# Attention heads 0 and 1 in turns of four blocks, their masks shared by two engines: a masked graph-attention kernel on one core

## The chip, the cores and the metric

The kernel runs on one core of one Trainium2 chip. The metric is the device time of one execution in microseconds (us), the median of several runs. Engines are named TensorE (PE in rows; PEld is its weight load), VectorE (DVE), ScalarE (ACT), GpSimd (POOL) and SyncE (SP), the queue that issues DMAs.

## The reference, cut to what matters

x is 2048 x 256 and adj 2048 x 2048 (int32). Layer 0 is masked attention with 8 heads of width 32, layer 1 a masked cosine attention with one head. Every value is float32.

```
q = x1.reshape(n, 8, 32).transpose(1, 0, 2) * 32 ** -0.5
k, vv = x2, v in the same form
scores = where(adj > 0, einsum('hnd,hmd->hnm', q, k), -9e15)
out0 = einsum('hnm,hmd->hnd', softmax(scores), vv)      # 8 heads, 2048 x 2048 each
x = layernorm(x + out0)
Wh = x @ W.T
sim = Wh @ Wh.T / (norms * norms.T + 1e-8), masked by adj and the diagonal
x = layernorm(x + softmax(sim) @ Wh)
```

## The kernel before, in words

Layer 0 handles one block at a time: one head and 256 query rows (two tiles of 128). A head has 8 blocks, and 8 heads make 64 blocks, one per **step**. In step k TensorE adds up the output of block k-1 (V0 to V3, matmuls on `pt` and `raw_v`), turns the exponentials of block k by transposes (T0 to T7, L528), and fills the scores of blocks k+1 and k+2 (S, L509). VectorE adds the mask to a unit of 1024 scores and takes the running minimum (L929; a block has four units, M0 to M3). ScalarE takes the exponential of a whole tile (L753). ScalarE and VectorE share the copies of the turned tiles to `pt` (L761, L958). In even steps the outputs of two blocks are taken from PSUM by ScalarE (`o_part`, L767), turned, and finished on VectorE: L964, L969 and L972, the last a product of two SBUF operands that writes `attn`.

The order in which each engine does this within a step is written by hand:

```python
    PE_ORDER = "V0 V1 V2 V3 S12 T0 T1 T2 S13 T3 T4 F T5 P S20 T6 T7 S21"
    ACT_ORDER = "C0 C1 O0 C2 C3 C4 C5 E0 C6 C7 E1"
    DVE_ORDER = "M0 M1 C1 M2 M3 F0 P0 C5 C6 C7"
```

Each head is **prepared**: q and k are loaded (`raw_q`, `raw_k`), GpSimd splits them into a high and a low part (`parts`), TensorE turns each of two halves (P), VectorE casts a half into `stage` (P0, L951), and SyncE replicates the half with eight DMAs into `q_hl` and `k_hl` (L327). The second half's cast waits until the first half's eight DMAs have landed. Heads 1 to 7 are prepared in steps 2 and 4 of the head ahead of them. Head 0 is prepared ahead of all steps: GpSimd splits four quarters (`split_first`, L383 and L386), and TensorE and VectorE take turns on them.

Each of the 16 **masks** (one row tile of adj, 128 x 2048 int32, made into a bf16 mask that holds 0 or a large negative number) stays in SBUF for all heads. Masks 0 to 3 are made by VectorE (L937), masks 4 to 15 by GpSimd (L391). Rows of adj come through two buffers, `adj_in`, so each load waits for the mask two before it. Block i of head 0 needs masks 2i and 2i+1, in steps -1 to 7 of the scoring: the scores of block s are masked in step s-1. Layer 1 (from 580 us on) is the same in both kernels.

Of the kernel before, what the change touches and what calls it, by code (L numbers as in the profile page):

```python
# [53 lines left out]
def build(nc, x, adj, x2, v, W, out):  # L54
# [36 lines left out]
    PRE = [("prep", i) for i in range(4)] + [("qk", 0, c) for c in range(SU)] + [("qk", 1, 0), ("qk", 1, 1)]
    PRE += [("qk", 1, 2), ("qk", 1, 3), ("qk", 2, 0), ("qk", 2, 1)]
    BODY_UNITS = [u for k in range(1, BODY + 1) for u in units_of(k)]
    assert len(PRE) % 2 == 0 and len(BODY_UNITS) % 2 == 0

    def exists(u):
        return LOOPS * BODY + u[1] < STEPS if u[0] == "qk" else u[0] == "fin" or u[1] < NB
    LAST_UNITS = [u for u in BODY_UNITS if exists(u) and u != ("fin", BODY)] + [("fin", BODY)]

    def unit(hp, key):  # L100

        units = LAST_UNITS if isinstance(hp, int) and hp == LOOPS else BODY_UNITS
        i = units.index(key)
        return i % 2, hp * len(BODY_UNITS) + (len(PRE) + i)

    def mask_unit(hp, kk, c):

        if kk == 2 and c < 2:
            return c, hp * len(BODY_UNITS) + (len(PRE) - 2 + c)
        return unit(hp, ("qk", kk, c))  # L110
# [1044 lines left out]
```

## Time and profile before

| what | value |
|---|---|
| median of 3 runs | 835.79 us (834.6 to 836.84) |
| profiled execution: its own time | 836.39 us |
| its span, first to last instruction | 834.6 us |
| TensorE, VectorE, ScalarE, GpSimd busy | 91%, 72%, 72%, 25% of the span |
| mean granted TensorE clock | 0.971 of full speed |

Busy time is that of instructions that compute; an idle time is put down to what ended it. A row of the trace in order of time reads: start in us, duration in us, engine, line, operation, what it writes and reads, its shape, how many instructions were merged, and in brackets the idle time before it and what released it.

### The profile page before, as it was taken

What the parts mean: (1) busy time and instruction counts of PE and PEld (TensorE: products, weight loads), DVE (VectorE), ACT (ScalarE), POOL (GpSimd) and SP (SyncE); (2) the same over time, 40 slices, a digit from 0 to 9 for tenths busy, and PEclk for the clock granted to TensorE, in tenths of its full rate; (3) what the DMA queues carried; (4) which work ended last, traced back from release to release, by engine and by line L of the source; (5) the groups of instructions that cost most, each with busy time, mean ns of one, the idle gap of its engine ahead of it and who ended that gap; (6) DMA issues with size and microseconds to landing.
All of it is one profiled execution on the core that took longest, in us unless ns stands there. A gap on an engine that the chain in (4) does not pass through costs nothing. (4 is left out here: it accounts for less than half of the span.)

```text
span 834.6 us, 16710 instructions
## 1 busy us (share of the span) xinstructions
PE 760.3 (91%) x6404; PEld 597.5 (72%) x6404; DVE 597.7 (72%) x1046; ACT 602.3 (72%) x918; POOL 205.6 (25%) x202
## 2 busy tenths in 40 slices
PE   3657579999999999999999999999869999999995
PEld 3445457777787777777877777777448888888885
DVE  3745458989988989989989988997554364464644
ACT  0534547899989989989989988998496646566561
POOL 5399990200200200200200200043732212122120
PEclk9988979999999999999999999999999999999998
DMA  8643655231230240240331331000000000000000
GB/s 232 159 147 106 188 166 130 39 75 22 34 87 13 33 96 4 37 92 12 40 81 22 39 71 33 1 2 1 1 1 1 1 1 26 2 26 1 26 1 26
DMA packets 61757, 43.27 MB, mean 52 GB/s; under 512 B 51696, under 2 KB 56048, under 8 KB 59632
## 3 DMA queue, kind: packets, MB, share of 16 engines
q1 hardware_dynamic: 61680, 42.22, 21.4%
q8 instruction: 52, 0.85, 0.4%
q14 instruction: 25, 0.20, 0.1%
HBM read 25.43 MB, written 2.10 MB: 33 GB/s over the span
## 5 line engine op out<-in xcount | busy, mean ns | idle before, releaser
L528 PE MATMUL turn_ps<-ident,prob 128*128 128x128 f32 x2048 | 265.3, 276 | 0.1
L761 ACT COPY pt<-turn_ps 128x512 f32<-128x512 f32 x360 | 194.2, 603 | 97.4 <-PE turn_ps L528 96.1
L528 PEld LDWEIGHTS turn_ps<-ident,prob 128*128 128x128 f32 x2048 | 241.8, 143 | 27.5 <-issue 1.8
L753 ACT ACTIVATE prob<-prob,neg_max 128x2048 f32<-128x2048 f32 x128 | 257.5, 2020 | 5.3 <-DVE neg_max L929 5.3
L509 PE MATMUL score_ps<-k_hl,q_hl 128*128 128x512 f32 x512 | 188.9, 451 | 32.3 <-DVE neg_max L929 22.4
L929 DVE CUSTOM_DVE_ANT_0 prob<-score_ps,mask,neg_max 128x1024 f32<-128x1024 f32 x128 | 164.3, 1284 | 32.3 <-PE score_ps L509 18.2
L929 DVE CUSTOM_DVE_ANT_0 prob<-score_ps,mask 128x1024 f32<-128x1024 f32 x128 | 155.7, 1216 | 36.1 <-POOL mask L391 32.5
L580 PE MATMUL o_ps<-pt,raw_v 128*32 128x256 f32 x2048 | 127.6, 390 | 0.3 <-DVE pt L958 0.3
L509 PEld LDWEIGHTS score_ps<-k_hl,q_hl 128*128 128x128 f32 x512 | 79.0, 195 | 66.6 <-DVE neg_max L929 50.8
L958 DVE COPY pt<-turn_ps 128x512 f32<-128x512 f32 x152 | 98.7, 684 | 17.7 <-PE turn_ps L528 15.3
L1079 DVE TENSOR_TENSOR prob<-score_ps,prob 128x512 f32<-128x512 f32 x64 | 44.0, 688 | 83.6 <-PE score_ps L708 83.2
L580 PEld LDWEIGHTS o_ps<-pt,raw_v 128*32 128x32 f32 x2048 | 60.8, 111 | 58.8 <-issue 27.4
L705 PE MATMUL score_ps<-w_hl 128*128 128x512 f32 x384 | 102.1, 402 | 0.7 <-DVE norm_bc L1057 0.7
L391 POOL TENSOR_SCALAR mask<-adj_in 128x2048 bf16<-128x2048 int32 x12 | 85.0, 7083 | 17.1 <-DMA adj_in<-in_adj 16.2
L725 PE MATMUL turn_ps<-wn_hl,e_hl 128*128 128x258 f32 x576 | 84.7, 292 | 1.8 <-DVE e_hl L1086 1.8
L882 ACT ACTIVATE prob<-prob 128x512 f32<-128x512 f32 x64 | 40.2, 629 | 62.2 <-DVE prob L1079 62.2
L406 POOL TENSOR_SCALAR parts<-raw_q 128x256 fp32r<-128x256 f32 x14 | 5.7, 404 | 318.9 <-DMA raw_v<-in_v 318.8
L471 POOL TENSOR_SCALAR e_hl<-prob 128x512 fp32r<-128x512 f32 x64 | 40.1, 626 | 168.5 <-PE o_ps L725 111.2
L705 PEld LDWEIGHTS score_ps<-w_hl 128*128 128x128 f32 x384 | 69.4, 193 | 12.6 <-DVE norm_bc L1057 0.9
L725 PEld LDWEIGHTS turn_ps<-wn_hl,e_hl 128*128 128x128 f32 x576 | 73.2, 189 | 2.3 <-issue 2.3
L871 ACT ACTIVATE prob<-norm_bc,eps,norm_col 128x512 f32<-128x512 f32 x64 | 51.2, 801 | 0.0
L1086 DVE TENSOR_TENSOR e_hl<-prob,e_hl 128x512 fp32r<-128x512 f32 x64 | 43.7, 683 | 6.9 <-POOL e_hl L471 6.9
(95 smaller groups left out, 547.0 us busy)
## 6 DMA issues: line engine op xcount, KB each, us to landing
adj_in<-in_adj SPq DMA_DIRECT2D x16, 1024.0 KB, 5.0
q_hl<-stage SPq DMA_DIRECT2D x56, 128.0 KB, 2.4
k_hl<-stage SPq DMA_DIRECT2D x56, 128.0 KB, 2.4
raw_q<-in_x SPq DMA_DIRECT2D x8, 256.0 KB, 3.6
raw_k<-in_x SPq DMA_DIRECT2D x8, 256.0 KB, 5.1
raw_v<-in_v SPq DMA_DIRECT2D x8, 256.0 KB, 5.4
x_raw<-in_x SPq DMA_DIRECT2D x1, 2048.0 KB, 8.2
out<-attn SPq DMA_DIRECT2D x3, 512.0 KB, 2.9
```

Source lines behind the costliest of these rows:

```text
L391: nc.gpsimd.tensor_scalar(mask[:, t, :], adj_in[t % 2][:], 0.0, MASKED, ALU.is_le, ALU.mult)\
L509: mm = pe.matmul(score_ps[:, slot, i * 512:(i + 1) * 512], q_hl[b][:, t * P:(t + 1) * P], k_hl[b][:, c0:c0 + 512], start=True, stop=True)
L528: mm = pe.transpose(turn_ps[bank_of(k, u)][:, j * P:(j + 1) * P], prob[:, (k % 2) * QT + i, (g * TG + j) * P:(g * TG + j + 1) * P], ident[:])
L580: mm = pe.matmul(o_ps[HD * q:HD * q + HD, k % 2, :], raw[b][2][:, j, :], pt[:, j, :], start=(g == 0 and k % 2 == 0), stop=(g == PVG - 1), ...
L705: pe.matmul(sim_bank(t), w_hl[:, a, kt, keys], w_hl[:, q, kt, bass.ds(blk * CC, CC)], start=(m == 0), stop=False, skip_group_check=True)
L725: mm = pe.matmul(wh_bank[i][:, 0:D + 2], e_hl[:, a, t % ESLOTS, i * P:(i + 1) * P], wn_hl[:, w, tk, :], start=(tk == 0 and m == 0), stop=( ...
L753: nc.scalar.activation(prob[:, slot, :], prob[:, slot, :], ACT.Exp, bias=neg_max[:, r, 1:2], scale=-1.0, accum_out=row_sum[:, r:r + 1]).th ...
L761: nc.scalar.copy(pt[:, g * TG:(g + 1) * TG, i * P:(i + 1) * P], turn_ps[bank_of(k, u)][:].rearrange("p (a b) -> p a b", a=TG)).then_inc(ac ...
L871: nc.scalar.activation(slot1(t), norm_bc[:, bass.ds((b + t // NT) * CC, CC)], ACT.Ln, bias=eps[:, 0:1], scale=norm_col[:, tk:tk + 1]).then ...
L929: nc.vector.tensor_tensor_reduce(out=prob[:, (kk % 2) * QT + i, h * CH:(h + 1) * CH], in0=score_ps[:, slot, :], in1=mask[:, t, h * CH:(h + ...
L958: nc.vector.tensor_copy(pt[:, g * TG:(g + 1) * TG, i * P:(i + 1) * P], turn_ps[bank_of(k, u)][:].rearrange("p (a b) -> p a b", a=TG)).then ...
L1079: nc.vector.tensor_tensor(slot1(t), sim_bank(t), slot1(t), ALU.mult).then_inc(sim_scaled, 1)
```

## The change

Heads 0 and 1 now alternate: blocks 0 to 3 of head 0, blocks 0 to 3 of head 1, blocks 4 to 7 of head 0, blocks 4 to 7 of head 1; then head after head as before. So head 1 is prepared in steps 0 and 1, and head 2 in steps 11 and 12 (`PREP_STEPS`). The masks are shared out anew: VectorE makes 0 to 4, mask 6 at the end of step 1 and mask 15 at the end of step 9; GpSimd makes 5, 7 and 8 to 14. The rows of adj for tiles 0 to 7 go through four buffers, two of them in the memory of `attn`. Head 0's preparation is done in four parts with both copies of a half at a time: ScalarE makes three high parts and VectorE three low parts, GpSimd the fourth; ScalarE takes k and the far half of q from PSUM. The load of k of head 0 is issued on ScalarE's queue. From head 2 on, q and k of a head are loaded as soon as the buffer is split, and v later. The loops over pairs of heads become one loop over steps, with the three `turn_ps` banks in one rotation.

```diff
+    BLOCKS = [(h, i) for h, i0 in ((0, 0), (1, 0), (0, 4), (1, 4)) for i in range(i0, i0 + 4)]
+    BLOCKS += [(h, i) for h in range(2, HEADS) for i in range(NB)]
...
+    PREP_STEPS = {1: (0, 1), 2: (11, 12)}
+    PREP_STEPS.update({h: (FIRST_STEP[h] - NB + 2, FIRST_STEP[h] - NB + 4) for h in range(3, HEADS)})
+    PREPS = {k: (h, i) for h, ks in PREP_STEPS.items() for i, k in enumerate(ks)}
...
-    PREP_STEPS = (2, 4)
...
+    UNITS = [("qk", 0, c) for c in range(SU)] + [("qk", 1, c) for c in range(SU)] + [("prep", 0), ("qk", 2, 0), ("qk", 2, 1)]
+    UNITS += [u for k in range(1, STEPS) for u in units_of(k)] + [("fin", STEPS)]
...
-        NEAR = 2 * QT
...
+        DVE_MASKS = (0, 1, 2, 3, 4, 6, 15)
+        POOL_MASKS = tuple(t for t in range(NT) if t not in DVE_MASKS)
...
+        adj_buffers = [adj_in[0][:], adj_in[1][:]]
+        adj_buffers += [attn[:, h * (NT // 2):(h + 1) * (NT // 2), :].bitcast(I32).rearrange("p a d -> p (a d)") for h in range(2)]
+        def adj_buffer(t):
+            return t % 4 if t < 8 else t % 2
...
+        def first_part(i):
+            half = slice((i // 2) * (NT // 2), (i // 2 + 1) * (NT // 2))
+            if i % 2 == 0:
+                rows = slice(0, 4, 2), slice(1, 4, 2)
+            else:
+                rows = slice(0, 2), slice(2, 4)
+            dst = (parts[0][:], parts[1][:], stage[:].rearrange("p (a r d) -> p a r d", r=4, d=HD), parts[0][:])[i]
+            src = raw[0][1 - i % 2][:, half, :].rearrange("p (a b) d -> p a b d", b=1).broadcast_to([P, NT // 2, 2, HD])
+            return src, dst[:, :, rows[0], :], dst[:, :, rows[1], :]
...
+            def load_qk(h):
+                if h >= 3:
+                    sp.wait_ge(parts_made, (h - 2) * 4)
+                elif h == 2:
+                    sp.wait_ge(far_lo, 1)
+                    sp.wait_ge(first_lo, 3)
+                load_q(h)
+                load_k(h)
+            load_q(0)
+            load_adj(0)
+            load_adj(1)
+            load_qk(1)
             sp.dma_start(w_raw[:], W.rearrange("(t p) d -> p t d", p=P)).then_inc(w_landed, 16)
-            for t in range(NT):
-                if t >= 2:
-                    sp.wait_ge(*mask_ready(t - 2))
-                sp.dma_start(adj_in[t % 2][:], adj_dram[t]).then_inc(adj_landed[t % 2], 16)
-                if t == 2 * QT - 1:
-                    load_head(slice(HD, 2 * HD), 1)
-                if t in REPLICATED_AFTER:
-                    replicate_half(0, 0, 1, REPLICATED_AFTER.index(t))
-            def next_heads(hp, b):
-                sp.wait_ge(pv_done, (hp * 2 + (b + 1)) * (NB * PVG))
-                load_head(bass.ds(hp * (2 * HD) + (2 + b) * HD, HD), b)
-            sp.wait_ge(*mask_ready(NT - 1))
+            load_adj(2)
+            load_adj(3)
+            load_v(0)
+            load_adj(4)
+            load_adj(5)
+            load_v(1)
+            load_adj(6)
+            load_adj(7)
+            replicate(1, 0)
+            load_adj(8)
+            load_adj(9)
+            replicate(1, 1)
+            load_qk(2)
+            for t in range(10, NT):
+                load_adj(t)
+            for t in (NT - 2, NT - 1):
+                sp.wait_ge(*mask_ready(t))
             sp.dma_start(x_raw[:], xt_dram).then_inc(x_landed, 16)
-            for hp in range(LOOPS):
-                next_heads(hp, 0)
-                replicate(hp, NB, 0)
-                next_heads(hp, 1)
-                replicate(hp + 1, 0, 1)
+            for h in range(2, HEADS):
+                if h + 1 < HEADS:
+                    load_qk(h + 1)
+                if h > 2:
+                    load_v(h)
+                replicate(h, 0)
+                if h == 2:
+                    load_v(h)
+                replicate(h, 1)
...
+            def split_far():
+                src, hi, lo = first_part(3)
+                pool.wait_ge(q_in[0], 16)
+                pool.wait_ge(first_filled, 1)
+                nc.gpsimd.tensor_scalar(hi, src, 1.0, 0.0, ALU.mult, ALU.add).then_inc(far_hi, 1)
+                pool.wait_ge(far_hi, 1)
+                nc.gpsimd.tensor_tensor(lo, src, hi.bitcast(F32), ALU.subtract).then_inc(far_lo, 1)
...
-            pool.wait_ge(raw_in[0], 48)
-            for i in range(4):
-                split_first(i)
-            split(1, 1, 48, (3, 4))
-            for t in range(NEAR + 4, NT):
+            split_far()
+            split(1)
+            for t in POOL_MASKS[:6]:
                 make_mask(t)
-            def body(hp):
-                for b in range(2):
-                    split(hp * 2 + (2 + b), b, hp * 48 + 96, [unit(hp, ("prep", b * NB + k))[1] + 1 for k in PREP_STEPS])
-            for hp in range(LOOPS):
-                body(hp)
+            split(2)
+            for t in POOL_MASKS[6:]:
+                make_mask(t)
+            for h in range(3, HEADS):
+                split(h)
...
-                prep(i, i % 2, i, i * 2 + 2)
+            turn_banks = [turn_ps[0][:], turn_ps[1][:]]
+            for i in range(2):
+                pe.wait_ge(first_lo, i + 1)
+                turn_first(i, [score_ps[:, i, 0:512], score_ps[:, i, 512:1024]])
+            pe.wait_ge(first_lo, 3)
+            turn_first(2, turn_banks)
+            scores(0, 0, *unit("qk", 0, 0))
+            scores(0, 1, *unit("qk", 0, 1))
+            pe.wait_ge(far_lo, 1)
+            turn_first(3, turn_banks)
...
+            def first_his():
+                for i, landed in enumerate((k_in[0], q_in[0], k_in[0])):
+                    act.wait_ge(landed, 16)
+                    src, hi, _ = first_part(i)
+                    nc.scalar.copy(hi, src).then_inc(first_hi, 1)
+            def take_first():
+                act.wait_ge(first_filled, 1)
+                nc.scalar.copy(k_hl[0][:, 0:CH], score_ps[:, 0, :]).then_inc(first_k, 1)
+                act.wait_ge(first_filled, 3)
+                for h in range(2):
+                    nc.scalar.copy(k_hl[0][:, CH + h * 512:CH + (h + 1) * 512], turn_ps[h][:]).then_inc(first_k, 1)
+                act.wait_ge(first_filled, 4)
+                for h in range(2):
+                    nc.scalar.copy(q_hl[0][:, CH + h * 512:CH + (h + 1) * 512], turn_ps[h][:]).then_inc(far_q, 1)
+            nc.scalar.dma_start(raw[0][1][:], kt_dram[:, :, head_cols(0)]).then_inc(k_in[0], 16)
             nc.scalar.preload_act_table_set("natural_log_exp_and_others")
             stand(act, o_taken)
+            first_his()
+            take_first()
...
+                if k == 1:
+                    make_mask(6)
+                elif k == 9:
+                    make_mask(15)
+            for i in range(3):
+                dve.wait_ge(first_hi, i + 1)
+                src, hi, lo = first_part(i)
+                nc.vector.tensor_tensor(lo, src, hi.bitcast(F32), ALU.subtract).then_inc(first_lo, 1)
+            dve.wait_ge(first_filled, 2)
+            nc.vector.tensor_copy(q_hl[0][:, 0:CH], score_ps[:, 1, :]).then_inc(first_q, 1)
+            for s in range(2):
+                for i in range(QT):
+                    make_mask(s * QT + i)
+                    mask_scores(s, 2 * i)
+                    mask_scores(s, 2 * i + 1)
+            make_mask(4)
+            prep(0)```

How the instructions stand. VectorE at its start, before: two casts of q, two of k (`q_hl`, `k_hl` of head 0), masks 0 and 1 between them, then block 0's four units.

```order
L943 CAST q_hl<-score_ps 128x1024 [waits unit_filled]
L937 TENSOR_SCALAR mask<-adj_in 128x2048 [waits adj_landed0]
L943 CAST q_hl<-score_ps 128x1024 [waits unit_filled]
L937 TENSOR_SCALAR mask<-adj_in 128x2048 [waits adj_landed1]
L943 CAST k_hl<-score_ps 128x1024 [waits unit_filled] x2
L929 ISA prob,neg_max<-score_ps,mask 128x1024 [waits unit_filled,near_mask_made]
```

The same place in the changed kernel: three subtractions that make the low parts, one cast, and one mask ahead of the first unit.

```order
L1069 TENSOR_TENSOR parts<-raw_k,parts 128x16x32 [waits first_hi]
L1069 TENSOR_TENSOR parts<-raw_q,parts 128x8x64 [waits first_hi]
L1069 TENSOR_TENSOR stage<-raw_k,stage 128x16x32 [waits first_hi]
L1071 CAST q_hl<-score_ps 128x1024 [waits first_filled]
L1012 TENSOR_SCALAR mask<-adj_in 128x2048 [waits adj_landed0]
L1004 ISA prob,neg_max<-score_ps,mask 128x1024 [waits unit_filled,dve_mask_made]
```

VectorE of the changed kernel from the end of block 1's scoring to the first unit of block 3 (rows of steps 0 and 1). Masks 4 and 6 and both casts of head 1 are here, and the second cast waits for the DMAs of the first.

```order
L1012 TENSOR_SCALAR mask<-adj_in 128x2048 [waits adj_landed0]
L1024 CAST stage<-score_ps 128x1024 [waits first_filled,unit_filled]
L1031 COPY pt<-turn_ps 128x4x128 [waits turned] x2
L1004 ISA prob,neg_max<-score_ps,mask 128x1024 [waits unit_filled,turned,dve_mask_made]
L1004 ISA neg_max 128x1
...
L1024 CAST stage<-score_ps 128x1024 [waits replicated,unit_filled]
L1031 COPY pt<-turn_ps 128x4x128 [waits pv_done,turned] x3
L1012 TENSOR_SCALAR mask<-attn 128x2048 [waits adj_landed2]
L1004 ISA prob,neg_max<-score_ps,mask 128x1024 [waits unit_filled,turned,dve_mask_made]
```

In the kernel before, the same stretch held two copies and three copies and neither a mask nor a cast. SyncE's queue before, around the replication of head 1: it stood behind 14 of the 16 loads of adj.

```order
L335 DMA adj_in<-in_adj 128x2048 [waits near_mask_made] x2
L335 DMA adj_in<-in_adj 128x2048 [waits far_mask_made] x8
L327 DMA q_hl<-stage 32x1024 [waits unit_emptied]
L327 DMA q_hl<-stage 32x1024 x3
L327 DMA k_hl<-stage 32x1024 x4
```

Now, SyncE from the loads of tiles 6 and 7 to those of tiles 10 to 15:

```order
L354 DMA attn<-in_adj 128x2048 [waits dve_mask_made] x2
L363 DMA q_hl<-stage 32x1024 [waits unit_emptied]
L363 DMA q_hl<-stage 32x1024 x3
L363 DMA k_hl<-stage 32x1024 x4
L354 DMA adj_in<-in_adj 128x2048 [waits dve_mask_made]
L354 DMA adj_in<-in_adj 128x2048 [waits pool_mask_made]
L363 DMA q_hl<-stage 32x1024 [waits unit_emptied]
L363 DMA q_hl<-stage 32x1024 x3
L363 DMA k_hl<-stage 32x1024 x4
L341 DMA raw_q<-in_x 128x16x32 [waits first_lo,far_lo]
L344 DMA raw_k<-in_x 128x16x32
L354 DMA adj_in<-in_adj 128x2048 [waits pool_mask_made] x6
```

The replication moved ahead of eight loads, and it now stands ahead of tile 8 in the queue.

## Rows read from the trace of the kernel before

**Rows 1.** The page: busy times, and two groups of instructions (busy, mean ns | idle).
```profile
PE 760.3 (91%) x6404; PEld 597.5 (72%) x6404; DVE 597.7 (72%) x1046; ACT 602.3 (72%) x918; POOL 205.6 (25%) x202
...
L761 ACT COPY pt<-turn_ps 128x512 f32<-128x512 f32 x360 | 194.2, 603 | 97.4 <-PE turn_ps L528 96.1
...
L1086 DVE TENSOR_TENSOR e_hl<-prob,e_hl 128x512 fp32r<-128x512 f32 x64 | 43.7, 683 | 6.9 <-POOL e_hl L471 6.9
```

**Rows 2.** Busy times in two windows: span, PE, PEld, DVE, ACT, POOL, granted clock, DMA.
```profile
23.20:126.00 102.80, 67.80 (x490) 48.76 (x488) 57.06 (x85) 50.87 (x71) 89.38 (x20) 0.85 0.49 149
...
207.09:270.74 63.65, 63.65 (x610) 49.46 (x609) 57.46 (x98) 57.24 (x83) 4.38 (x8) 1.00 0.25 47
```

**Rows 3.** Waits from 23.2 to 126 us: total us, times, longest us.
```profile
DVE prob L929 <- POOL mask L391: 32.5, 8, 5.0
```

**Rows 4.** The load of `raw_k` for head 0, issued at 1.30 us.
```profile
DMA to landing us min/median/max: 5.0/5.0/5.0
```

**Rows 5.** All 16 loads of `adj_in`, 1 MB each.
```profile
DMA to landing us min/median/max: 4.7/5.0/7.4
```

**Rows 6.** In order of time, the start: all engines.
```profile
10.42 1.94 PE L497 MATMUL score_ps<-ident,parts 128*128 128x128 f32 x8 [10.42 <-POOL parts L386]
...
13.33 2.39 POOL L386 TENSOR_TENSOR parts<-raw_k,parts 128x256 fp32r<-128x256 f32 x2
13.54 1.60 DVE L937 TENSOR_SCALAR mask<-adj_in 128x2048 bf16<-128x2048 int32 x1
...
23.20 1.22 DVE L929 CUSTOM_DVE_ANT_0 prob<-score_ps,mask 128x1024 f32<-128x1024 f32 x1 [1.06 <-PE score_ps L509]
...
28.42 2.36 DVE L937 TENSOR_SCALAR mask<-adj_in 128x2048 bf16<-128x2048 int32 x2
...
38.29 1.93 PE L580 MATMUL o_ps<-pt,raw_v 128*32 128x256 f32 x32
```

**Rows 7.** In order of time, steps 8 to 12: the `o_part` copies, V of steps 9, 10.
```profile
143.42 0.60 ACT L767 COPY o_part<-o_ps 128x512 f32<-128x512 f32 x1
...
147.33 1.93 PE L580 MATMUL o_ps<-pt,raw_v 128*32 128x256 f32 x32
...
154.75 1.50 PE L580 MATMUL o_ps<-pt,raw_v 128*32 128x256 f32 x24
...
158.78 0.61 ACT L767 COPY o_part<-o_ps 128x512 f32<-128x512 f32 x1
...
175.21 0.61 ACT L767 COPY o_part<-o_ps 128x512 f32<-128x512 f32 x1
```

**Rows 8.** In order of time: GpSimd's masks and VectorE's L972 within them.
```profile
68.34 7.08 POOL L391 TENSOR_SCALAR mask<-adj_in 128x2048 bf16<-128x2048 int32 x1
...
69.57 3.41 DVE L972 TENSOR_TENSOR attn<-o_sum,inv_sum 128x128 f32<-128x128 f32 x1
...
89.83 21.41 POOL L391 TENSOR_SCALAR mask<-adj_in 128x2048 bf16<-128x2048 int32 x3
...
100.57 1.06 DVE L972 TENSOR_TENSOR attn<-o_sum,inv_sum 128x128 f32<-128x128 f32 x1
```

**Rows 9.** Line L972, all executions: ns min/median/max, first and last start.
```profile
L972 DVE TENSOR_TENSOR attn<-o_sum,inv_sum x32: 291/291/3407, 69.6 to 589.3; 128x128 f32<-128x128 f32 x32
```

**Rows 10.** In order of time: the first half's replication for head 1, and the cast behind it.
```profile
97.31 2.49 SPq L327 DMA_DIRECT2D q_hl<-stage  x4
...
99.84 2.97 SPq L327 DMA_DIRECT2D k_hl<-stage  x4
...
107.36 1.22 DVE L951 CAST stage<-score_ps 128x1024 fp32r<-128x1024 f32 x1 [5.73 <-DMA k_hl<-stage]
```

**Rows 11.** DMA issues from 160 to 172 us: KB each, median us to landing.
```profile
q_hl<-stage SPq DMA_DIRECT2D x4, 128.0 KB, 2.4
```

**Rows 12.** In order of time: twelve transposes behind a TensorE idle time of 3.16 us, and later.
```profile
44.40 2.39 PE L528 MATMUL turn_ps<-ident,prob 128*128 128x128 f32 x12
...
47.09 1.47 PE L528 MATMUL turn_ps<-ident,prob 128*128 128x128 f32 x12
```

More of the change, by code:

```diff
@@ L85, in units_of, with unit @@
             u.append(("fin", k))
-        if k % NB in PREP_STEPS:
+        if k in PREPS:
             u.append(("prep", k))
         u += [("qk", k + 2, 0), ("qk", k + 2, 1)]
-        return u
-    PREP_STEPS = (2, 4)
[L91 to L110, printed above, removed]
+        return [a for a in u if a[0] != "qk" or a[1] < STEPS]
+    UNITS = [("qk", 0, c) for c in range(SU)] + [("qk", 1, c) for c in range(SU)] + [("prep", 0), ("qk", 2, 0), ("qk", 2, 1)]
+    UNITS += [u for k in range(1, STEPS) for u in units_of(k)] + [("fin", STEPS)]
+    def unit(*key):
+        n = UNITS.index(key)
+        return n % 2, n
     PE_ORDER = "V0 V1 V2 V3 S12 T0 T1 T2 S13 T3 T4 F T5 P S20 T6 T7 S21"
@@ L490, in take_unit, with turn_first @@
                 pe.wait_ge(unit_emptied, n - 1)
+            def turn_first(i, banks):
+                dst = (parts[0][:], parts[1][:], stage[:].rearrange("p (a r d) -> p a r d", r=4, d=HD), parts[0][:])[i]
+                for t in range(8):
+                    mm = pe.transpose(banks[t // 4][:, (t % 4) * P:(t % 4 + 1) * P],
+                                      dst[:, t, :, :].bitcast(F32).rearrange("p a b -> p (a b)"), ident[:])
+                mm.then_inc(first_filled, 1)
             def prep(i, slot, n, made):
@@ L774, in step @@
                     if kind == "C" and not by_dve(k, i):
-                        copy(hp, k, i)
+                        copy(k, i)
                     elif kind == "O" and k % 2 == 0:
-                        take_o(hp * (BODY // 2) + (k // 2 - 1))
-                    elif kind == "E" and more:
-                        exp_tile(mask_unit(hp, k + 1, 2 * i + 1)[1], k + 1, i)
+                        take_o(k // 2 - 1)
+                    elif kind == "E" and k + 1 < STEPS:
+                        exp_tile(unit("qk", k + 1, 2 * i + 1)[1], k + 1, i)
             def step0():
@@ L808, in root_var @@
                                      scale=-0.5).then_inc(rstd_made, 1)
-            for k in range(1, BODY):
-                step(LOOPS, k)
+            for k in range(1, STEPS):
+                step(k)
                 if k in LN_STEPS[:-1]:
@@ L1009, in _ @@
+            make_mask(4)
+            prep(0)
             for u in range(TU):
                 if by_dve(0, u):
-                    copy(0, 0, u, True)
-            for hp in range(LOOPS):
-                for k in range(1, BODY + 1):
-                    step(hp, k)
+                    copy(0, u)
             def row_stats(c):
```

347 lines of the change are left out of this document (162 added, 185 removed).

## The prediction

> **What bounds the kernel now.** I read the page first: TensorE is busy 91% of the span, and no other engine over 72% [rows 1], so the question is where TensorE's missing 9% lies. The busy times by window answer it. In one head of the steady part, 207 to 271 us, TensorE is busy for all of its 63.65 us; from 23.2 to 126 us it is busy for 67.8 of 102.8 us, at a mean granted clock of 0.85, while GpSimd is busy for 89.4 us, which is the making of masks [rows 2]. The waits of that stretch say who is late: VectorE's scoring waits 32.5 us for GpSimd's masks, eight times, up to 5.0 us each [rows 3]. A mask takes GpSimd 7.08 us, and three in a row take 21.41, so the next starts at once [rows 8]. A block of head 0 needs two fresh masks, over 14 us, where a steady block takes 63.65 / 8 = 7.96. So the first eight steps run at GpSimd's pace and all later ones at TensorE's.
>
> The second place is the start: the first unit is scored at 23.20 us, behind four rounds of splitting, turning and casting [rows 6].
>
> **The steady ruler.** The `o_part` copies give the pace: a pair of steps without a preparation takes 158.78 - 143.42 = 15.36 us, one with a preparation 16.43 [rows 7], so a prepared half costs 1.07 us of TensorE. V of step 9 starts at 147.33 us and that of step 10 at 154.75, an odd step of 7.42 [rows 7]. From step 9 on the two kernels do the same work at the same pace: the same number of steps and preparations (2 for head 2 either way), the same masks in SBUF, layer 1 untouched. The saving is thus what V of step 9 gains, less what comes later. The early loads of q and k cost nothing, since they move less than a block's time of DMA and GpSimd is idle there (4.4 us busy in 63.65 [rows 2]).
>
> **The change, part by part.**
>
> *Start.* k of head 0 was issued at 1.30 us and landed 5.0 us later, at 6.3 [rows 4]. I keep 6.3 for both q and k: k is issued earlier now, but shares the engines with q. Then a high part on ScalarE (0.60, by the copies of the same size) and a low part on VectorE (0.68) [rows 1], three rounds of eight transposes at 1.94 each [rows 6], the casts beside them, and the first scores, some 1.2 us: 6.3 + 1.3 + 5.8 + 1.2 = 14.6, with hand-overs 14.9 us in place of 23.20. From there VectorE is the chain up to V of step 1. It has eight units (a block's four take 28.42 - 23.20 = 5.2, so 10.4), masks 1 to 4 (2.36 for two [rows 6], so 4.7), a cast of 1.22 [rows 10] and two copies of about 0.65: 17.6 us. V of step 1 starts at 32.5 us; it was 38.29 [rows 6]. **-5.8.** The fourth part of q, on GpSimd, lies beside this.
>
> *Masks out of the way.* V of step 1 to V of step 9 took 147.33 - 38.29 = 109.0 us. With masks in time it is four pairs, 61.4, and one prepared half, 1.07: 62.5. **-46.5.** In time they are: GpSimd makes 5 (from about 27 us, when its rows have landed) and 7 (done about 41), needed at about 36 and 48. Masks 8 to 14 are needed from 84 us on, in steps 7 to 10, for blocks 8 to 11, and at 7.15 us each they are done by about 100, each some 9 us or more early. The loads feed this: 5.0 us each at the median [rows 5].
>
> *Work added on VectorE at the path.* In step 1 VectorE has four units (5.2), a cast (1.2), three copies (2.0) and mask 6 (1.2), and waits for the turning ahead of the cast, some 2 us: 11.7 against TensorE's 7.42 + 1.07 = 8.5. **+3.2.** Mask 15 sits in an odd step in which VectorE is nearly full: **+1.2.**
>
> *The replication of head 1.* Issuing eight DMAs takes 5.5 us (97.31 to 102.81) and the last lands 2.4 later when the queues are free [rows 10, 11], so 7.9 us; behind a load of adj it took until 107.36, 10 us, and the cast waited 5.7 [rows 10]. Now two halves follow each other within one step, SyncE's queue holds the loads of tiles 8 and 9 between them, and TensorE wants the second half about 8 us after its cast. Behind the waiting cast stand copies 5 to 7 and mask 6. Bounds 0 and 5.7; the first half meets only the end of tile 7's load, the second those of 8 and 9, but mask 6 gives it time. I take **+0.4.** For head 2 the same sequence spans steps 11 and 12, one step apart; no load of adj is left then, so 0.
>
> Sum so far: 836.4 - 5.8 - 46.5 + 3.2 + 1.2 + 0.4 = 788.9 against the profiled execution.
>
> *GpSimd's masks against VectorE.* L972 takes 0.291 us [rows 9], but 3.41 and 1.06 when GpSimd is making a mask [rows 8]. The first ended at 72.98, 4.64 us after that mask's start. The second lies in the mask that started two periods of 7.15 before the end of three, that is at 96.98, and ended 4.65 after it. So VectorE's product of two SBUF operands waits until 4.65 us into a mask. The masks that VectorE makes itself suffer too: 1.60 instead of 1.18 where GpSimd's subtraction stood at work, which in turn took 2.39 for two [rows 6]. The trace has no VectorE mask during a GpSimd mask; the bounds are 0 (it slips in) and 7.1 (a whole mask). Mask 4 comes to VectorE at about 29.4 us, with GpSimd's mask 5 at work from about 27: it is freed after 2.0 by the 4.65 rule, after 4.5 by the whole mask; I take 3.2. Mask 6 comes at about 47, when tile 8's rows are just landing, so it may be ahead of GpSimd (0), or behind by 3.5 to 5.9; I take 2.0. The products in steps 2, 4, 6 and 8 meet a mask about 0.65 of the time with 2.3 us left on average: 1.5 each, 6 in all, of which VectorE's slack and the wait for head 1 absorb a good part; I take 3.0, bounds 0 and 14. **+8.2.** TensorE pays once more behind a stall: twelve transposes take 2.39 us behind an idle time of 3.2, and 1.47 later [rows 12], the granted clock between its levels there. I add 0.6 for one.
>
> [...] The Trainium skill (VectorE: DVE Perf Modes, "Mode 2×_2P") lets a one-source operation in SBUF take both ports at two elements a cycle; the 2048 elements of a mask in 1.18 us, against 1024 from PSUM in 1.22, agree.
>
> Total: 788.9 + 8.2 + 0.6 = 797.7 us, and the runs' median is 0.6 below the profiled execution: **797.0 us**, 0.954 of before.
>
> **The rivals.**
> - *Port waits are absorbed* (0.15): VectorE's masks slip between GpSimd's. 785 to 791 us, likeliest 788.3. For it: only two products were seen to wait. Against it: both waited whenever a mask was at work.
> - *GpSimd's mask blocks VectorE's to its end* (0.20). Mask 4 pays 4.5, mask 6 5.9 with 1.4 behind it at the lower clock, the four products up to the end of a mask, some 3 each: 24 in place of 8.8, 812 us (803 to 818). For it: the 4.65 was read from an operation that only reads two operands; a mask also writes. The rule of the exclusive lock in the Trainium skill (SBUF — State Buffer, "Who interferes with whom") would have it so.
> - *The start is late* (0.08). k's small pieces on ScalarE's queue share the DMA engines with the 2 MB of tiles 0 and 1 behind q. At the worst k lands with those, 5 us later: 802 us. For it: a 1 MB load under such traffic took 7.4 us [rows 5].
> - *The change doesn't free the blocks: another feed takes over* (0.06). Replication behind adj loads misses the step, at 5.7 us for each half and again for head 2, and the masks behind it are late: 815 to 825.
> - *Slower than before* (0.03). The steady part is TensorE's alone, so any rise counts 55 times: at 0.7 us or more per step from step 9 on, the gain is gone; at 0.8, 841 us. It could come from the new rotation of the three PSUM banks, if a transpose met a copy that isn't done. Against it: the old order met all three phases of that rotation, and the pairs stayed at 15.4 and 16.4.
>
> **How the numbers follow.** The forecast proper (792 to 802) has 0.46; the rivals have 0.15, 0.20, 0.08, 0.06 and 0.03; no change at all 0.02. The range from 786 to 812 leaves out the fast edge of the first rival (0.04), the part of the second above 812 (0.08), and the last ones (0.08). A difference of 0.3% is about what a measurement of this kernel can tell from none. All cases but the last two are below 833, so faster has 0.95, the same 0.02, slower 0.03.
>
> **What the changed profile would show.** The first scoring near 14.9 us and V of step 1 near 36 (32.5 plus mask 4's wait); no or hardly any wait of the scoring for a mask; masks 4 and 6 on VectorE at 3 to 7 us instead of 1.2, and L1046 (the old L972) over 1 us in some of its first four; the granted clock from 40 us on near 1.00; `o_part` copies 15.36 and 16.43 apart from step 10; everything from step 16 on shifted by about 39 us. The prediction is wrong if the steady pace moved, if masks 5 or 7 are late, or if the cast of head 1's second half waits over 3 us for its DMAs.

## The result, and the profile after

| | before | changed |
|---|---|---|
| median of 4 runs | 836.19 us (834.6 to 836.84) | 808.62 us (807.15 to 811.79) |
| ratio, 95% interval | | 0.968 [0.965, 0.970] |
| profiled execution | 836.39 us, span 834.6 | 807.29 us, span 805.5 |
| granted TensorE clock | 0.971 | 0.982 |

The change made the kernel 27.6 us faster; the forecast was 39.2. Direction and range (786 to 812) held. 11.6 us are missing, and the trace says where. The page answers to [rows 1]; the last line is the group of GpSimd's masks (busy, mean ns | idle before them).

```profile
PE 748.8 (93%) x6404; PEld 589.8 (73%) x6404; DVE 613.0 (76%) x1049; ACT 606.3 (75%) x926; POOL 179.6 (22%) x185
...
L440 POOL TENSOR_SCALAR mask<-adj_in 128x2048 bf16<-128x2048 int32 x8 | 57.5, 7191 | 11.0 <-DMA adj_in<-in_adj 10.5
```

VectorE's busy time rose by 15.3 us, from 597.7 [rows 1], though its new work comes to 2: three masks (3.7) and three subtractions (2.1) more, three casts (3.7) fewer. The rest is waiting: an instruction that is held up by GpSimd after it has started, as the mask of 8.09 us below, is counted as busy. The list of waits from 12.4 to 126 us says that the feed is cured: it names a GpSimd mask for one wait of the scoring, of 2.2 us, where there were 32.5 us before [rows 3]. But other waits stand there now (total us, times, longest us):

```profile
PEld score_ps L570 <- DVE neg_max L1004: 14.3, 11, 6.8
...
PEld score_ps L570 <- DVE stage L1024: 8.8, 2, 8.6
...
PE o_ps L638 <- DVE pt L1031: 4.4, 2, 3.2
```

TensorE waits for VectorE. In order of time, steps 0 and 1:

```profile
13.86 1.23 DVE L1004 CUSTOM_DVE_ANT_0 prob<-score_ps,mask 128x1024 f32<-128x1024 f32 x1
...
28.05 7.09 POOL L440 TENSOR_SCALAR mask<-adj_in 128x2048 bf16<-128x2048 int32 x1 [5.86 <-DMA adj_in<-in_adj]
28.13 8.09 DVE L1012 TENSOR_SCALAR mask<-adj_in 128x2048 bf16<-128x2048 int32 x1
35.23 7.93 POOL L440 TENSOR_SCALAR mask<-attn 128x2048 bf16<-128x2048 int32 x1
37.41 1.22 PE L570 MATMUL score_ps<-k_hl,q_hl 128*128 128x512 f32 x2 [8.16 <-DVE stage L1024]
38.56 3.64 PE L638 MATMUL o_ps<-pt,raw_v 128*32 128x256 f32 x32
...
42.13 0.99 PE L570 MATMUL score_ps<-k_hl,q_hl 128*128 128x512 f32 x2
...
43.34 1.23 DVE L1004 CUSTOM_DVE_ANT_0 prob<-score_ps,mask 128x1024 f32<-128x1024 f32 x1 [2.18 <-POOL mask L440]
...
47.80 22.26 POOL L440 TENSOR_SCALAR mask<-adj_in 128x2048 bf16<-128x2048 int32 x3 [4.64 <-DMA adj_in<-in_adj]
49.06 1.93 PE L638 MATMUL o_ps<-pt,raw_v 128*32 128x256 f32 x32
...
50.05 5.91 DVE L1012 TENSOR_SCALAR mask<-attn 128x2048 bf16<-128x2048 int32 x1
57.29 1.22 PE L570 MATMUL score_ps<-k_hl,q_hl 128*128 128x512 f32 x2 [6.29 <-DVE neg_max L1004]
58.31 2.76 PE L590 MATMUL turn_ps<-ident,prob 128*128 128x128 f32 x12
```

The start is as forecast, a microsecond better: first scoring at 13.86 us (14.9 forecast, 23.20 before [rows 6]). Then VectorE comes to mask 4 at 28.13 us, 0.08 us after GpSimd began mask 5, and the mask takes 8.09 us in place of 1.22. It ends at 36.22, which is 1.08 behind the end of GpSimd's mask (28.05 + 7.09 = 35.14): VectorE waited for all of it and then did its own work. GpSimd's next mask is the longer for that, 7.93. The cast of head 1 stands behind mask 4, so TensorE idles 8.16 us, and the V behind the idle time takes 3.64 us in place of 1.93. Mask 6 repeats it at 50.05: 5.91 us, to the end of GpSimd's mask 8 (47.80 + 7.08 = 54.88) and 1.08 more. The wait of 2.18 us at 43.34 is named after GpSimd's mask 7, which ended at 43.16, but that unit belongs to block 2 and needs mask 5, which was ready at 35.14. Its scores were filled at 43.12 (42.13 + 0.99), so it waited for TensorE, and in these eight steps no unit waited for a GpSimd mask.

Three of the products L1046 (the old L972):

```profile
62.98 14.25 POOL L440 TENSOR_SCALAR mask<-adj_in 128x2048 bf16<-128x2048 int32 x2
64.67 2.94 DVE L1046 TENSOR_TENSOR attn<-o_sum,inv_sum 128x128 f32<-128x128 f32 x1
...
81.91 21.41 POOL L440 TENSOR_SCALAR mask<-adj_in 128x2048 bf16<-128x2048 int32 x3
82.36 4.18 DVE L1046 TENSOR_TENSOR attn<-o_sum,inv_sum 128x128 f32<-128x128 f32 x1
...
87.29 2.79 PE L638 MATMUL o_ps<-pt,raw_v 128*32 128x256 f32 x24 [3.16 <-DVE pt L1031]
...
102.57 0.29 DVE L1046 TENSOR_TENSOR attn<-o_sum,inv_sum 128x128 f32<-128x128 f32 x1
```

The first two end 4.63 us behind the start of a mask (64.67 + 2.94 - 62.98; 82.36 + 4.18 - 81.91), as the two of before did, 4.64 and 4.65 [rows 8]. The third starts 6.3 us into the last mask of those three (81.91 + 21.41 - 7.08 = 96.24) and isn't held at all. So the product and the mask follow different rules against the same GpSimd instruction: the product comes free at about 4.6 of 7.1 us, the mask at the end.

Busy times in windows, in the columns of [rows 2]: the stretch of both mask waits, the first eight steps, and a steady stretch.

```profile
49.06:66.08 17.02, 10.73 (x78) 8.64 (x77) 14.15 (x14) 6.38 (x10) 16.86 (x3) 0.80 0.82 203
12.40:102.00 89.60, 65.54 (x516) 47.94 (x514) 78.25 (x95) 52.66 (x76) 74.84 (x25) 0.89 0.67 205
...
120.00:183.65 63.65, 62.76 (x598) 48.90 (x588) 57.60 (x98) 56.22 (x80) 4.40 (x8) 1.00 0.43 92
```

From 12.4 to 102 us TensorE is busy for 65.5 of 89.6 us. The steady pace did not move. V of step 9 and the `o_part` copies around it:

```profile
115.25 0.61 ACT L826 COPY o_part<-o_ps 128x512 f32<-128x512 f32 x1
...
119.16 1.93 PE L638 MATMUL o_ps<-pt,raw_v 128*32 128x256 f32 x32
...
131.57 0.61 ACT L826 COPY o_part<-o_ps 128x512 f32<-128x512 f32 x1
...
148.04 0.61 ACT L826 COPY o_part<-o_ps 128x512 f32<-128x512 f32 x1
```

The pair with mask 15 takes 16.32 (15.36 forecast with 1.2 on top), one with a preparation 16.47 (16.43). V of step 9 moved from 147.33 [rows 7] to 119.16, 28.2 us. The two traces differ by 29.1 us in all: from there to the last `o_part` copy the changed kernel is 1.1 us slower (440.95 for 439.82), and behind it 2.1 us faster (245.39 for 247.45).

### The profile page after: what moved, and what is told of

Same layout as the page of the kernel before. It is cut to its first block and busy times, and to the rows that moved or that the text cites. A ratio compares the mean times of both kernels' runs of the same rounds, so it can differ in the third digit from the quotient of the medians.

```text
span 805.5 us, 16721 instructions
## 1 busy us (share of the span) xinstructions
PE 748.8 (93%) x6404; PEld 589.8 (73%) x6404; DVE 613.0 (76%) x1049; ACT 606.3 (75%) x926; POOL 179.6 (22%) x185
## 5 line engine op out<-in xcount | busy, mean ns | idle before, releaser
L590 PE MATMUL turn_ps<-ident,prob 128*128 128x128 f32 x2048 | 261.8, 274 | 0.1
L590 PEld LDWEIGHTS turn_ps<-ident,prob 128*128 128x128 f32 x2048 | 238.0, 142 | 26.7 <-issue 0.8
L570 PE MATMUL score_ps<-k_hl,q_hl 128*128 128x512 f32 x512 | 186.0, 445 | 22.4 <-DVE neg_max L1004 13.8
L1004 DVE CUSTOM_DVE_ANT_0 prob<-score_ps,mask,neg_max 128x1024 f32<-128x1024 f32 x128 | 164.4, 1284 | 34.0 <-PE score_ps L570 19.6
L1004 DVE CUSTOM_DVE_ANT_0 prob<-score_ps,mask 128x1024 f32<-128x1024 f32 x128 | 155.8, 1217 | 3.2 <-POOL mask L440 2.2
L638 PE MATMUL o_ps<-pt,raw_v 128*32 128x256 f32 x2048 | 127.7, 389 | 4.7 <-DVE pt L1031 4.7
L570 PEld LDWEIGHTS score_ps<-k_hl,q_hl 128*128 128x128 f32 x512 | 77.8, 192 | 55.8 <-DVE neg_max L1004 40.4
L1031 DVE COPY pt<-turn_ps 128x512 f32<-128x512 f32 x152 | 98.6, 685 | 15.5 <-PE turn_ps L590 13.1
L638 PEld LDWEIGHTS o_ps<-pt,raw_v 128*32 128x32 f32 x2048 | 60.5, 111 | 63.2 <-issue 32.2
L440 POOL TENSOR_SCALAR mask<-adj_in 128x2048 bf16<-128x2048 int32 x8 | 57.5, 7191 | 11.0 <-DMA adj_in<-in_adj 10.5
## 6 DMA issues: line engine op xcount, KB each, us to landing
q_hl<-stage SPq DMA_DIRECT2D x56, 128.0 KB, 2.4
k_hl<-stage SPq DMA_DIRECT2D x56, 128.0 KB, 2.4
```

The source lines that it names most:

```text
L440: nc.gpsimd.tensor_scalar(mask[:, t, :], adj_buffers[adj_buffer(t)], 0.0, MASKED, ALU.is_le, ALU.mult)\
L570: mm = pe.matmul(score_ps[:, slot, i * 512:(i + 1) * 512], q_hl[b][:, t * P:(t + 1) * P], k_hl[b][:, c0:c0 + 512], start=True, stop=True)
L590: mm = pe.transpose(turn_ps[bank_of(s, u)][:, j * P:(j + 1) * P], prob[:, (s % 2) * QT + i, (g * TG + j) * P:(g * TG + j + 1) * P], ident[:])
L638: mm = pe.matmul(o_ps[HD * q:HD * q + HD, s % 2, :], raw[b][2][:, j, :], pt[:, j, :], start=(g == 0 and s % 2 == 0), stop=(g == PVG - 1), ...
L1004: nc.vector.tensor_tensor_reduce(out=prob[:, (s % 2) * QT + i, h * CH:(h + 1) * CH], in0=score_ps[:, slot, :], in1=mask[:, t, h * CH:(h + ...
L1031: nc.vector.tensor_copy(pt[:, g * TG:(g + 1) * TG, i * P:(i + 1) * P], turn_ps[bank_of(s, u)][:].rearrange("p (a b) -> p a b", a=TG)).then ...
```

## The experiments

The theory at this point: the sum without port waits, 788.3 us, is right, and VectorE loses about 20 us to GpSimd's masks, by three items: mask 4, mask 6, and the products. Rivals: something else in the first eight steps costs it (the replications, VectorE's added work, the order of the blocks). All medians are of four executions; before took 835.69 to 836.03 beside them.

### e1: mask 5 behind mask 4

```diff
             def make_mask(t):
                 pool.wait_ge(*adj_ready(t))
+                if t == 5:
+                    pool.wait_ge(dve_mask_made, 5)
```

> The changed kernel, with one wait more: GpSimd starts mask 5 only when VectorE has made mask 4. Theory A (VectorE's mask, read and written in SBUF through both of its ports, waits for GpSimd's running mask to its very end): mask 4 takes 1.2 us instead of 8.09, V of step 1 starts at about 31.5 us instead of 38.56 and its 32 matmuls take 1.93 instead of 3.64; the total falls by 7 to 9 us, to 800, less if mask 6 still meets mask 8 at a worse moment (803). Rival B (mask 4 is slow for its rows' late landing or the DMA traffic): mask 4 stays near 8 us, GpSimd's masks come 8 us later, and the total is 808 to 815.

802.84 us (798.03 to 806.27), ratio 0.960 [0.956, 0.965]. One wait added to GpSimd, 5.8 us less. Profiled execution, in order of time:

```profile
27.99 1.22 DVE L1014 TENSOR_SCALAR mask<-adj_in 128x2048 bf16<-128x2048 int32 x1
29.38 7.09 POOL L442 TENSOR_SCALAR mask<-adj_in 128x2048 bf16<-128x2048 int32 x1 [7.32 <-DVE mask L1014]
31.06 1.93 PE L640 MATMUL o_ps<-pt,raw_v 128*32 128x256 f32 x32
...
46.04 1.22 DVE L1014 TENSOR_SCALAR mask<-attn 128x2048 bf16<-128x2048 int32 x1
46.15 15.21 POOL L442 TENSOR_SCALAR mask<-adj_in 128x2048 bf16<-128x2048 int32 x2
```

Mask 4 takes 1.22 us, and V of step 1 starts 7.5 us earlier. Mask 6 was ahead of GpSimd's mask 8 by 0.11 us here and took 1.22 as well; GpSimd paid 0.96 (15.21 for two masks, 14.25 elsewhere). That such a margin decides several microseconds would explain the wide scatter of this kernel's executions, but only this one has a trace.

### e2 and e3: mask 8 behind mask 6, and both waits

```diff
+                if t == 8:
+                    pool.wait_ge(dve_mask_made, 6)
```

> The changed kernel, with one wait more: GpSimd starts mask 8 only when VectorE has made mask 6. Theory A (a VectorE mask waits for GpSimd's running mask to its end): mask 6 takes 1.2 us instead of 5.91, step 2 loses its 6.3 us stall of TensorE and the slow matmuls behind it; the total falls by 5 to 7 us, to about 802. The two products L1046 in steps 2 and 4 move against the masks and may cost 0 to 4.6 each. Rival B (late rows): mask 6 stays near 6 us and the total stays at 808.

799.65 us (796.22 to 803.59), 0.957 [0.953, 0.961]. Not a clean test of mask 6 alone: in the profiled execution mask 4, too, slipped in, 0.24 us ahead of GpSimd (VectorE 28.12, GpSimd 28.36), so both masks took 1.22.

> Both waits: GpSimd's mask 5 after VectorE's mask 4, mask 8 after mask 6. Theory A: both VectorE masks take 1.2 us, the two savings add up, 793 to 797 us. What is left over the 789 that the sum without port waits gave are the products L1046 that meet a mask (each 0 to 4.65). Rival C (the stalls only move: masks 5, 7 or 8 on GpSimd come too late, or the replication of head 1 becomes the wait in step 2): the total stays at 800 or above, and the scoring waits for GpSimd's masks or for DMAs.

797.4 us (796.25 to 798.64), 0.954 [0.952, 0.956], 0.4 above what I expected. With both waits the order of these masks is fixed, and the scatter is 2.4 us, where e1 and e2 had 8.2 and 7.4. The changed kernel leaves both orders open and scatters by 4.6, e7 below by 1.8, so it isn't shown that the open order makes the scatter. So the two masks cost 11.2 us, 808.62 - 797.4, with the slow matmuls behind their stalls. The products still pay:

```profile
59.89 14.25 POOL L444 TENSOR_SCALAR mask<-adj_in 128x2048 bf16<-128x2048 int32 x2
...
67.83 3.86 DVE L1050 TENSOR_TENSOR attn<-o_sum,inv_sum 128x128 f32<-128x128 f32 x1
...
72.44 1.50 PE L642 MATMUL o_ps<-pt,raw_v 128*32 128x256 f32 x24 [2.84 <-DVE pt L1035]
...
86.45 4.20 DVE L1050 TENSOR_TENSOR attn<-o_sum,inv_sum 128x128 f32<-128x128 f32 x1
```

### e4 and e5: the product with one operand in SBUF

The sum that the product reads is left in PSUM, in a part of the unit that nothing uses then; the unit's slot comes back after the product instead of before it.

```diff
-                nc.vector.tensor_reduce(o_sum[:], score_ps[:, slot, 0:512]....then_inc(unit_emptied, 1)
-                nc.vector.tensor_tensor(attn[...], o_sum[:], inv_sum...)
+                total = score_ps[:, slot, 512:512 + 2 * QT * HD].rearrange("p (i d) -> p i d", d=HD)
+                nc.vector.tensor_reduce(total, score_ps[:, slot, 0:512]....then_inc(o_reduced, 1)
+                nc.vector.tensor_tensor(attn[...], total, inv_sum...)
+                dve.wait_ge(attn_made, k // 2)
+                dve.sem_inc(unit_emptied, 1)
```

> Both waits of the kernel before in this list, and the finishing sum is written to PSUM instead of SBUF, so that the product L1046 has one SBUF operand; the slot is given back behind the product instead of behind the sum. Theory A2 (the product is late since its second SBUF operand comes through what GpSimd's mask reads through): all 32 products take about 0.3 us, and the total is 3 to 7 us under that with both waits, 788 to 792. Rival D (any VectorE write to attn waits for GpSimd, whatever the operands): the products of steps 2 to 6 still take 1 to 4.6 us and nothing is gained. If the later return of the slot costs, the steady pairs rise above 15.36 and 16.42 us.

With both waits: 792.38 us (792.01 to 794.9), 0.949 [0.947, 0.951], again 0.4 above the range expected.

> The changed kernel with the finishing sum in PSUM in all 32 places, and no wait added. Theory A2 (only the second SBUF operand of the product waits for GpSimd's mask): the products of steps 2 and 4 fall from 2.94 and 4.18 to 0.3 us, worth 7 us and about 1 more of slow matmuls; the later return of the slot costs 0.26 us in each pair with a preparation, 3 us in all; the masks 4 and 6 still meet GpSimd's. Together 801 to 806, with the scatter of the changed kernel. Rival D (nothing gained): 810 to 812.

Alone: 805.96 us (803.04 to 806.74), 0.964 [0.962, 0.967], 2.7 less than the changed kernel. In both kernels all 32 products take 0.29 us. In the one with both waits one starts 0.41 us into a mask and this one 3.99, where a product of two SBUF operands would have been held:

```profile
78.58 21.41 POOL L445 TENSOR_SCALAR mask<-adj_in 128x2048 bf16<-128x2048 int32 x3
82.57 0.29 DVE L1052 TENSOR_TENSOR attn<-score_ps,inv_sum 128x128 f32<-128x128 f32 x1
```

So it is the second SBUF operand that waits. The gain, 5.0 us beside e3, is smaller than the waits of 7.5 us that fell away, because the later return of the slot costs TensorE 0.25 us in a pair with a preparation (16.68 instead of 16.43, steps 12 to 14). In the kernel without the waits mask 4 was ahead of GpSimd by 0.55 us and took 1.22, against what I expected, and mask 6 was caught in full, by 0.22 us:

```profile
45.91 15.10 POOL L441 TENSOR_SCALAR mask<-adj_in 128x2048 bf16<-128x2048 int32 x2
46.13 7.94 DVE L1013 TENSOR_SCALAR mask<-attn 128x2048 bf16<-128x2048 int32 x1
```

### e6: all masks on VectorE

```diff
-        DVE_MASKS = (0, 1, 2, 3, 4, 6, 15)
+        DVE_MASKS = tuple(range(NT))
...
                 if k == 1:
                     make_mask(6)
+                    make_mask(7)
+                elif 2 <= k <= 9:
+                    make_mask(k + 6)
```

> The changed kernel with all 16 masks on VectorE: 5 behind 4, 6 and 7 at the end of step 1, 8 to 15 one each at the ends of steps 2 to 9. GpSimd makes none, so nothing meets its masks. Theory A: every mask takes 1.2 us and every product 0.3, and each mask costs TensorE about 1.0 to 1.2 us as mask 15 did (16.32 against 15.36 for the pair): nine masks are 9 to 11 us above the sum without port waits, 798 to 800, thus 8 to 11 us under the changed kernel. Rival E (VectorE, 90% busy in the steady part, can't catch up and the delay grows step by step): 808 or more.

797.89 us (795.41 to 798.6), 0.954 [0.952, 0.956]: 10.7 us better than the changed kernel with no GpSimd mask at all. GpSimd's help costs more than it brings as long as it collides. Each extra mask costs TensorE 0.9 us, as a pair with two masks takes 17.14 to 17.28 where 15.36 is steady.

### e7: without the turns

Head 0, then head 1, with the shares, the start, the buffers and the rotation of the change. Since head 1 is prepared later, four things move along: its replications stand behind more loads of adj, mask 15 is made at the end of step 5, GpSimd splits head 2 behind all of its masks, and head 2 is prepared in steps 10 and 12.

```diff
-    BLOCKS = [(h, i) for h, i0 in ((0, 0), (1, 0), (0, 4), (1, 4)) for i in range(i0, i0 + 4)]
+    BLOCKS = [(h, i) for h in range(2) for i in range(NB)]
...
-    PREP_STEPS = {1: (0, 1), 2: (11, 12)}
+    PREP_STEPS = {1: (2, 4), 2: (10, 12)}
```

> The changed kernel without the turns: head 0's eight blocks, then head 1's; preparation of heads 1 and 2 in steps 2, 4, 10, 12; masks shared as in the changed kernel, but mask 15 at the end of step 5; loads of adj 8 to 11 ahead of head 1's first replication, 12 to 15 behind it; GpSimd splits head 2 behind all masks. If the turns are what took the wait for masks away, the scoring waits for GpSimd again: nine masks at 7.15 us from about 28 us end near 95 to 100 us, V of step 9 starts at 117 to 125 us instead of 111, and the total is 812 to 822. Rival F (the share-out and the early start did it all): within 2 us of the changed kernel.

809.13 us (808.72 to 810.51), 0.969 [0.967, 0.971]: the same as with the turns. I had expected it some 3 to 13 us slower. Mask 4 takes 7.87 us here and mask 6 5.57, so it pays the same waits for GpSimd; the scoring waits for a GpSimd mask once, 2.7 us. Read alone, this says that the turns are worth nothing and the earlier start and the new shares made the whole gain.

### e8: the repaired kernel

Mask 5 on VectorE too, GpSimd's mask 8 behind mask 6, and the sum in PSUM for steps up to 8 only, so that later slots return as before.

```diff
-        DVE_MASKS = (0, 1, 2, 3, 4, 6, 15)
+        DVE_MASKS = (0, 1, 2, 3, 4, 5, 6, 15)
...
+                if t == 8:
+                    pool.wait_ge(dve_mask_made, 7)
...
+                if k <= NB:
+                    (the sum in PSUM, as above)
```

> A version against all meetings: mask 5 on VectorE behind mask 4, GpSimd's mask 8 waits for VectorE's mask 6, and the finishing sum is in PSUM in steps 2 to 8 alone. From the kernel with both waits and the sum in PSUM everywhere (792.4 us) it saves the 2.4 us for which the scoring waited for GpSimd's mask 5, less 1.2 for making it, and 0.26 us in each of 12 pairs with a preparation: 787 to 790. Rival: if mask 7 on GpSimd runs when mask 6 comes to VectorE, it costs up to 6 us, 793 to 795.

**789.07 us** (788.08 to 790.4), 0.944 [0.943, 0.946], the fastest of all. In order of time:

```profile
28.42 2.36 DVE L1015 TENSOR_SCALAR mask<-adj_in 128x2048 bf16<-128x2048 int32 x2
33.12 2.96 PE L641 MATMUL o_ps<-pt,raw_v 128*32 128x256 f32 x32
...
42.69 1.93 PE L641 MATMUL o_ps<-pt,raw_v 128*32 128x256 f32 x32
43.68 1.22 DVE L1015 TENSOR_SCALAR mask<-attn 128x2048 bf16<-128x2048 int32 x1
45.05 21.41 POOL L443 TENSOR_SCALAR mask<-adj_in 128x2048 bf16<-128x2048 int32 x3 [1.50 <-DVE mask L1015]
...
52.58 0.70 PE L573 MATMUL score_ps<-k_hl,q_hl 128*128 128x512 f32 x2 [2.11 <-DMA k_hl<-stage]
...
54.56 1.93 PE L641 MATMUL o_ps<-pt,raw_v 128*32 128x256 f32 x32
...
100.72 1.93 PE L641 MATMUL o_ps<-pt,raw_v 128*32 128x256 f32 x32
```

And its window, beside that of the changed kernel above: TensorE is busy for 79.4 of 89.6 us.

```profile
12.40:102.00 89.60, 79.44 (x696) 59.76 (x700) 78.30 (x124) 69.48 (x99) 66.44 (x24) 0.96 0.69 205
```

### e9: the repaired kernel without the turns

> The kernel of e8 (mask 5 on VectorE, GpSimd's mask 8 behind mask 6, the sum kept in PSUM up to step 8) but with heads 0 and 1 one after the other, as in e7: preparations in steps 2, 4, 10 and 12, mask 15 after step 5. It asks what the turns are worth once VectorE no longer waits for GpSimd. Theory 1, without turns GpSimd's pace bounds: in e7 the scoring waited for GpSimd's mask at 88.76 us and V of that block's step came at 105.79; GpSimd's masks 8 to 13 can't end before about 46 + 6 x 7.14 = 89 here either, since mask 8 now waits for mask 6. So V of step 7 stays near 105 us, the waits for L442's masks grow from 2.7 us to over 10 us in all, and the time is 805 to 809 us, with 17 to 19 us for the turns against e8. Theory 2, the turns are worth nothing, since e7 was as fast as the changed kernel: 787 to 792 us, within 3 us of e8. Between the two (793 to 804) the masks would be late but partly hidden by TensorE's own work. Masks 4 and 6 take 1.2 us and products 0.29 by either.

808.48 us (806.57 to 809.07), 0.967 [0.965, 0.969]: theory 1, and the time is that of e7. Masks 4 and 5 (2.36 us for both) and the products (0.29) wait no more. Mask 6 does, against what I expected: without head 1's casts it comes to VectorE earlier, at 39.02 us, while GpSimd makes mask 7, and takes 5.26 us in place of 1.22. Then seven masks run on GpSimd without a gap, and the scoring waits for four of them, 12.8 us in all:

```profile
36.11 7.09 POOL L445 TENSOR_SCALAR mask<-attn 128x2048 bf16<-128x2048 int32 x1 [15.40 <-DMA attn<-in_adj]
...
39.02 5.26 DVE L1013 TENSOR_SCALAR mask<-attn 128x2048 bf16<-128x2048 int32 x1
...
44.44 50.05 POOL L445 TENSOR_SCALAR mask<-adj_in 128x2048 bf16<-128x2048 int32 x7 [1.24 <-DVE mask L1013]
...
73.04 1.22 DVE L1005 CUSTOM_DVE_ANT_0 prob<-score_ps,mask 128x1024 f32<-128x1024 f32 x1 [4.46 <-POOL mask L445]
...
120.12 1.93 PE L641 MATMUL o_ps<-pt,raw_v 128*32 128x256 f32 x32
```

The last row is V of step 9, 19.4 us behind the repaired kernel's 100.72, which is the difference of the medians (808.48 - 789.07 = 19.4). How much of that is mask 6's wait rather than the missing turns? GpSimd's chain bounds from mask 9 on (the first of the four waits ends at 58.72 us), and its mask 8, which stands behind mask 6, started 1.24 us after mask 7 had ended. Without the wait the chain could have started at most that much earlier, so I estimate 1.2 us or less. The four kernels form a square:

| | waits for GpSimd stand | repaired (in turns all, without turns all but mask 6's) |
|---|---|---|
| heads one after the other | 809.13 | 808.48 |
| heads in turns | 808.62 | 789.07 |

Two limits lie side by side in the first eight steps: GpSimd's pace of masks and VectorE's waits for GpSimd. Taking away either alone brings 0.5 or 0.7 us, which is less than the kernels scatter, and both together 20. The changed kernel removed the first and kept the second.

## Why the prediction was right in direction and 11.6 us off

- **What bounds.** Right: GpSimd's masks bounded the first eight steps. The scoring's waits for them fell from 32.5 to 2.2 us by the list, and that last one was TensorE's.
- **Start.** 14.9 us forecast, 13.86 measured; V of step 1 32.5 forecast, 31.06 to 31.29 where mask 4 is not held (e1, e3). 1.2 to 1.4 us better.
- **Masks out of the way, VectorE's added work, replication.** 62.5 + 3.2 + 0.4 = 66.1 us from V of step 1 to V of step 9 forecast; the repaired kernel takes 67.6 (33.12 to 100.72). Of the 1.5 us more, 1.4 lie in steps 1 and 2 (33.12 to 54.56, 21.4 us for 20.0 forecast), where TensorE waits 2.11 us at 52.58 for the replication of head 1's second half, forecast at 0.4; the better start pays for it. The prediction named as a sign of being wrong that the second half's cast waits over 3 us for its DMAs. In the changed kernel it doesn't wait at all, since mask 4 has made it late, but in e1, e2 and e5, where mask 4 isn't held, it waits 3.90, 3.57 and 3.81 us (1.82 and 1.75 in e3 and e4): the term was too small there, hidden by the larger miss. Mask 15: 1.2 forecast, 0.96 measured. Head 2's preparation in steps 11 and 12: 0, as forecast.
- **The sum without port waits**, 788.3 us as a median, is what the repaired kernel measured, 789.07. It has one mask more on VectorE and the sum in PSUM, so it is near that sum, not equal to it in every term.
- **Steady pace.** Unchanged, as forecast: 1.1 us more in 440. Layer 1, the same code, took 2.1 us less in the one trace.
- **The term that failed: "GpSimd's masks against VectorE", 8.2 us and 0.6 for the clock, in place of about 19.5** (808.62 - 789.07). By item, forecast against the changed kernel's trace: mask 4 3.2 against 6.87 (8.09 - 1.22), mask 6 2.0 against 4.69 (5.91 - 1.22), the products 3.0 against 6.54 (2.65 + 3.89), together 18.1; the rest lies in slow matmuls such as the V of 3.64 us. Three things went wrong in it. I took 3.2 as a middle of 2.0 and 4.5, though a wait comes by one rule or the other; the low end came from the product's 4.65 us, a rule that does not hold for the mask. I expected GpSimd to have begun mask 5 at 27, so even the upper end, 4.5, was too low; it began at 28.05, 0.08 ahead of mask 4. And I let VectorE's slack absorb half of what the products would wait; hardly any of it was. VectorE is as full there as TensorE in the repaired kernel (78.3 and 79.4 of 89.6 us), and V of step 6 comes at 79.65 us in e3 and at 75.75 in e4. It was 0.64 us ahead at step 4 already (61.02 and 60.38), so 3.3 of the 3.57 us that the one product between had waited went through.
- **The rivals.** The second described what happened to the masks, a block to GpSimd's end, and its 803 to 818 us hold the result. Its 812 was too high since it let the products wait to the end as well. The first, absorbed waits, is refuted by e1 to e4. The third didn't happen (13.86 us), and the fifth neither (steady pace). The fourth, another feed, cost nothing in the changed kernel; what it named, the replication, shows at 2.1 us in the repaired one. e9 is the old feed again, GpSimd's masks: without the turns it takes all of the repair back. In the working of the range, the last ones that it leaves out add up to 0.11 (0.06, 0.03 and 0.02), not 0.08.
- **What the profile would show.** V of step 1 near 36: 38.56. Masks at 3 to 7 us: 8.09 and 5.91. Clock near 1.00 from 40 us on: it missed, at 0.80 from 49.06 to 66.08, where TensorE had idled 8.16 us before and idles 6.29 us within. In the repaired kernel, without these idle times, the same window is at 1.00. Shift of 39 us: 27.04 at the last `o_part` (587.15 to 560.11).

The Trainium skill (SBUF — State Buffer, "Who interferes with whom") says that for a one-source instruction in the two-port mode, whoever issues first holds the pair of ports that VectorE and GpSimd share for the whole instruction. The masks, which by their pace use both ports as the prediction says, agree: 1.22 us when VectorE was first by 0.11 us (e1), 7.94 when it was second by 0.22 (e5). The same section says that an instruction with at most one SBUF input, outside that mode, doesn't contend; the product out of PSUM agrees, 0.29 us at 3.99 us into a mask. For a product with two SBUF inputs the traces of before, the change, e1, e2, e3 and e7 show the end 4.63 to 4.65 us after the start of GpSimd's mask, eleven times, and no wait where the product starts 6.1 us or more into it, five times. Why then and not at the mask's end stays open. The product only reads through what they share and VectorE's mask also writes, so GpSimd may have done its reading by then; no run here tests that.

## What to carry to other kernels

Before work is split between VectorE and GpSimd, list VectorE's instructions that would run beside GpSimd's long ones. The mask here, which reads and writes SBUF, could wait a whole GpSimd instruction, and everything behind it with it; two waits on GpSimd's side, which has time, brought 11 us. When a bottleneck is removed and the time moves less than it should, look for a second limit that ran in parallel, and test both together: undone one at a time, either looked worthless. And between two bounds that are two different mechanisms, choose one of them with a chance instead of a value in the middle.
